# Third layer's attention: scores open the step, and probabilities are turned and used in the step that makes them

### Which function is being tuned?

```python
def _L2_xattn_ref(image_features, text_features, Wq, bq, Wk, bk, Wv, bv):
    query = jnp.einsum('bqi,ih->bqh', image_features, Wq) + bq
    key = jnp.einsum('bkt,th->bkh', text_features, Wk) + bk
    value = jnp.einsum('bkt,th->bkh', text_features, Wv) + bv
    scale = 1.0 / jnp.sqrt(jnp.asarray(HID, query.dtype))
    scores = jnp.einsum('bqh,bkh->bqk', query, key) * scale
    weights = jax.nn.softmax(scores, axis=-1)
    return jnp.einsum('bqk,bkh->bqh', weights, value)
...
    x = x + _L1_ffn_ref(_layernorm(x, axis=-1), ...)
    x = x + _L2_xattn_ref(_layernorm(x, axis=-1), ctx_768, ...)
    x = x + _L2_ffn_ref(_layernorm(x, axis=-1), ...)
```

### Which lines change?

Before the loop, group 0 gets its turned input, keys and queries, and groups 0 and 1 their statistics and normalization. In step n TensorE now runs the scores of group n, turns the input of group n+1, makes the values of group n and keys and queries of group n+1, and then, in the same step, turns the probabilities of group n and multiplies them with the values. ScalarE copies the turned input of the next group ahead of the exponential, and the next keys and queries ahead of the turned probabilities. VectorE opens the step with the two additions of group n-1, runs the whole softmax of group n, and ends with statistics and normalization of group n+2. GpSimd fetches context and takes the power for group n+2, context first. The steps are written out instead of looped. The `steps` helper wrote two steps ahead, a loop of two steps a turn, and three behind.

```diff
@@ -709,36 +709,37 @@
         v2, pT2 = work[0:S2, 512:1024], work[0:S2, 1024:1536]
 
         def attn2_pe(pe):
+
             s = s2
             phase_start(pe, PH2)
             pe.wait_ge(loads.l2, 16 * 5)
 
-            def step(n, u):
-                if within(n, 0, NG):
-                    pe.wait_ge(s.xn, n + 1)
-                    at_least(pe, s.xt_sb, n)
-                    for i in range(G):
-                        ins = pe.transpose(bank[0][:, i * P:(i + 1) * P], xn[:, i, :], ident[:, :])
-                    ins.then_inc(s.xt_ps, 1)
-                    pe.wait_ge(s.ctx, n + 1)
-                    at_least(pe, s.k_sb, n)
-                    pe.matmul(bank[2][:, 0:G * S2], l2w[0:DC, 1, :], ctx_b[:, u, :], start=True, stop=True)\
-                      .then_inc(s.k_ps, 1)
-                    pe.wait_ge(s.xt_sb, n + 1)
-                    at_least(pe, s.q_sb, n)
-                    pe.matmul(bank[1][:, :], l2w[:, 0, :], xnT[:, 0, :], start=True, stop=True).then_inc(s.q_ps, 1)
-                if within(n, 1, NG + 1):
-                    at_least(pe, s.v_sb, n - 1)
-                    for i in range(G):
-                        ins = pe.matmul(bank[3][0:S2, i * D:(i + 1) * D], ctx_b[:, 1 - u, i * S2:(i + 1) * S2],
-                                        l2w[0:DC, 2, :], start=True, stop=True)
-                    ins.then_inc(s.v_ps, 1)
-                    pe.wait_ge(s.probs, n)
-                    at_least(pe, s.pt_sb, n - 1)
-                    for i in range(G):
-                        ins = pe.transpose(bank[5][0:S2, i * P:(i + 1) * P], score[:, 1 - u, i * S2:(i + 1) * S2],
-                                           ident[:, :])
-                    ins.then_inc(s.pt_ps, 1)
+            def turn_input(m):
+
+                pe.wait_ge(s.xn, m + 1)
+                at_least(pe, s.xt_sb, m)
+                for i in range(G):
+                    ins = pe.transpose(bank[0][:, i * P:(i + 1) * P], xn[:, i, :], ident[:, :])
+                ins.then_inc(s.xt_ps, 1)
+
+            def make_keys(m):
+
+                pe.wait_ge(s.ctx, m + 1)
+                at_least(pe, s.k_sb, m)
+                pe.matmul(bank[2][:, 0:G * S2], l2w[0:DC, 1, :], ctx_b[:, m % 2, :], start=True, stop=True)\
+                  .then_inc(s.k_ps, 1)
+
+            def make_queries(m):
+
+                pe.wait_ge(s.xt_sb, m + 1)
+                at_least(pe, s.q_sb, m)
+                pe.matmul(bank[1][:, :], l2w[:, 0, :], xnT[:, 0, :], start=True, stop=True).then_inc(s.q_ps, 1)
+
+            turn_input(0)
+            make_keys(0)
+            make_queries(0)
+
+            for n in range(NG + 1):
                 if within(n, 0, NG):
                     pe.wait_ge(s.q_sb, n + 1)
                     pe.wait_ge(s.k_sb, n + 1)
@@ -747,78 +748,119 @@
                         ins = pe.matmul(bank[4][:, i * S2:(i + 1) * S2], q2[:, i * P:(i + 1) * P],
                                         k2[:, i * S2:(i + 1) * S2], start=True, stop=True)
                     ins.then_inc(s.s_ps, 1)
-                if within(n, 1, NG + 1):
-                    pe.wait_ge(s.v_sb, n)
-                    pe.wait_ge(s.pt_sb, n)
-                    at_least(pe, s.added, n - 1)
+                if within(n, 0, NG - 1):
+                    turn_input(n + 1)
+                if within(n, 0, NG):
+                    at_least(pe, s.v_sb, n)
+                    for i in range(G):
+                        ins = pe.matmul(bank[3][0:S2, i * D:(i + 1) * D], ctx_b[:, n % 2, i * S2:(i + 1) * S2],
+                                        l2w[0:DC, 2, :], start=True, stop=True)
+                    ins.then_inc(s.v_ps, 1)
+                if within(n, 0, NG - 1):
+                    make_keys(n + 1)
+                    make_queries(n + 1)
+                if within(n, 0, NG):
+                    pe.wait_ge(s.probs, n + 1)
+                    at_least(pe, s.pt_sb, n)
+                    for i in range(G):
+                        ins = pe.transpose(bank[5][0:S2, i * P:(i + 1) * P], score[:, n % 2, i * S2:(i + 1) * S2],
+                                           ident[:, :])
+                    ins.then_inc(s.pt_ps, 1)
+                if within(n, 0, NG):
+                    pe.wait_ge(s.v_sb, n + 1)
+                    pe.wait_ge(s.pt_sb, n + 1)
+                    at_least(pe, s.added, n)
                     for i in range(G):
                         ins = pe.matmul(bank[6][:, i * D:(i + 1) * D], pT2[:, i * P:(i + 1) * P],
                                         v2[:, i * D:(i + 1) * D], start=True, stop=True)
                     ins.then_inc(s.y_ps, 1)
-
-            steps(pe, step, NG + 1, 2, 3)
             phase_end(pe)
 
         def attn2_act(act):
+
             s = s2
             phase_start(act, PH2)
             act.wait_ge(loads.l2, 16 * 5)
 
-            def step(n, u):
-                if within(n, 0, NG):
-                    act.wait_ge(s.xt_ps, n + 1)
-                    at_least(act, s.q_ps, n)
-                    nc.scalar.copy(xnT[:, 0, :], bank[0][:, :]).then_inc(s.xt_sb, 1)
-                    act.wait_ge(s.k_ps, n + 1)
-                    at_least(act, s.s_ps, n)
-                    nc.scalar.activation(k2, bank[2][:, 0:G * S2], ACT.Identity, bias=l2b[:, 1:2]).then_inc(s.k_sb, 1)
-                    act.wait_ge(s.q_ps, n + 1)
-                    nc.scalar.activation(q2, bank[1][:, :], ACT.Identity, bias=l2b[:, 0:1]).then_inc(s.q_sb, 1)
-                if within(n, 1, NG + 1):
-                    act.wait_ge(s.v_ps, n)
-                    at_least(act, s.y_ps, n - 1)
-                    nc.scalar.copy(v2, bank[3][0:S2, :]).then_inc(s.v_sb, 1)
-                    act.wait_ge(s.pt_ps, n)
-                    nc.scalar.copy(pT2, bank[5][0:S2, :]).then_inc(s.pt_sb, 1)
+            def copy_input(m):
+
+                act.wait_ge(s.xt_ps, m + 1)
+                at_least(act, s.q_ps, m)
+                nc.scalar.copy(xnT[:, 0, :], bank[0][:, :]).then_inc(s.xt_sb, 1)
+
+            def copy_keys_queries(m):
+
+                act.wait_ge(s.k_ps, m + 1)
+                at_least(act, s.s_ps, m)
+                nc.scalar.activation(k2, bank[2][:, 0:G * S2], ACT.Identity, bias=l2b[:, 1:2]).then_inc(s.k_sb, 1)
+                act.wait_ge(s.q_ps, m + 1)
+                nc.scalar.activation(q2, bank[1][:, :], ACT.Identity, bias=l2b[:, 0:1]).then_inc(s.q_sb, 1)
+
+            copy_input(0)
+            copy_keys_queries(0)
+            for n in range(NG):
+                if within(n, 0, NG - 1):
+                    copy_input(n + 1)
                 if within(n, 0, NG):
                     act.wait_ge(s.shift, n + 1)
-                    e = score[:, u, 0:G * S2]
+                    e = score[:, n % 2, 0:G * S2]
                     nc.scalar.activation(e, e, ACT.Exp, scale=D ** -0.5).then_inc(s.ex, 1)
-
-            steps(act, step, NG + 1, 2, 3)
+                    act.wait_ge(s.v_ps, n + 1)
+                    at_least(act, s.y_ps, n)
+                    nc.scalar.copy(v2, bank[3][0:S2, :]).then_inc(s.v_sb, 1)
+                if within(n, 0, NG - 1):
+                    copy_keys_queries(n + 1)
+                if within(n, 0, NG):
+                    act.wait_ge(s.pt_ps, n + 1)
+                    nc.scalar.copy(pT2, bank[5][0:S2, :]).then_inc(s.pt_sb, 1)
             phase_end(act)
 
         def attn2_pool(pool):
+
             s = s2
             phase_start(pool, PH2)
             clear_last_phase(pool, PH2)
 
             def fetch(n, u):
+
                 at_least(pool, s.v_ps, n - 1)
                 pool.tensor_copy(ctx_b[:, u, :], ctxT[:, ds(n * G * S2, G * S2)]).then_inc(s.ctx, 1)
 
             fetch(0, 0)
             ln_rstd(pool, s, 0, 0, G)
-
-            def step(n, u):
-                if within(n, 0, NG - 1):
-                    ln_rstd(pool, s, n + 1, 1 - u, G)
-                    fetch(n + 1, 1 - u)
-
-            steps(pool, step, NG + 1, 2, 3)
+            fetch(1, 1)
+            ln_rstd(pool, s, 1, 1, G)
+
+            for n in range(NG + 1):
+                u = n % 2
+                if within(n, 0, NG - 2):
+                    fetch(n + 2, u)
+                    ln_rstd(pool, s, n + 2, u, G)
             phase_end(pool)
 
         def attn2_dve(dve):
+
             s = s2
             phase_start(dve, PH2)
             dve.wait_ge(loads.l2, 16 * 5)
+
             ln_stats(dve, s, 0, 0, G)
+            ln_stats(dve, s, 1, 1, G)
             ln_apply(dve, s, 0, 0, G, s.xt_ps)
-
-            def step(n, u):
-                if within(n, 0, NG - 1):
-                    ln_stats(dve, s, n + 1, 1 - u, G)
+            ln_apply(dve, s, 1, 1, G, s.xt_ps)
+
+            for n in range(NG + 1):
+                u = n % 2
                 e = score[:, u, 0:G * S2].rearrange("p (h j) -> p h j", j=S2)
+                if within(n, 1, NG + 1):
+                    dve.wait_ge(s.y_ps, n)
+                    x = X[:, (n - 1) * G:n * G, :]
```

(25 more changed lines are left out.)

### What did one profiled run look like?

How to read it: one execution, slowest core, us unless ns; L and a number is a source line. 1 busy time by engine, 2 the same in 40 slices (tenths; PEclk the granted TensorE clock), 3 DMA queues, 4 the chain that set the end, 5 groups by cost and what they waited for, 6 DMA issues and landing times.

```text
span 1609.1 us, 26695 instructions
## 1 busy us (share of the span) xinstructions
PE 1296.7 (81%) x7807; PEld 1033.0 (64%) x7808; DVE 868.6 (54%) x2396; ACT 700.6 (44%) x1677; POOL 408.4 (25%) x577
## 2 busy tenths in 40 slices
PE   7999952629997999999996899887319994787488
PEld 6999851416776999999986566555206662565346
DVE  4888765310103777777776376657402323776543
ACT  4666621214443666666662234343103332666331
POOL 1111025770003333333312000022250004665200
PEclk9999956558998999999996599977559996999679
DMA  8200010122321000000004000000021110000001
GB/s 204 86 0 0 0 40 26 40 102 83 108 85 30 14 12 11 13 13 11 11 4 164 0 9 7 3 1 24 11 90 53 41 41 23 16 15 7 1 14 39
DMA packets 56611, 58.56 MB, mean 36 GB/s; under 512 B 12673, under 2 KB 46513, under 8 KB 55409
## 3 DMA queue, kind: packets, MB, share of 16 engines
q1 hardware_dynamic: 50411, 45.26, 9.3%
q0 software_dynamic: 6144, 12.60, 2.7%
HBM read 35.98 MB, written 21.86 MB: 36 GB/s over the span
## 4 chain that ended last, share of the span: by engine, by line
PE 65%; DVE 12%; POOL 8%; issue 6%; ACT 4%; DMA 2%; DVEq 1%; POOLq 1%; SPq 0%; ACTq 0%
PE banks L375 13%; PE banks L483 7%; PE banks L498 6%; POOL slots_x L1674 5%; PE banks L1495 5%; PE banks L1956 4%; PE banks L1838 4%; PE banks L1848 4%; PE banks L1503 4%; PE banks L524 3%; PE banks L510 3%; PE banks L1974 2%; PE banks L1352 2%; ACT sb_raw L1141 1%; DVE sb_X L2087 1%
## 5 line engine op out<-in xcount | busy, mean ns | idle before, releaser
L375 PE MATMUL banks<-sb_ctxT,sb_fold 96*128 (+1 forms) x1536 | 250.3, 299 | 9.6 <-POOLq L285 9.0
L375 PEld LDWEIGHTS banks<-sb_ctxT,sb_fold 96*128 96x128 f32 x1536 | 217.0, 194 | 10.7 <-POOLq L285 9.2
L483 PE MATMUL banks<-sb_work 128*128 128x128 f32 x960 | 136.0, 278 | 2.0 <-issue 1.8
L317 POOL TENSOR_TENSOR sb_ve<-sb_mv,sb_epss 128x1 f32<-128x1 f32 (+1 forms) x104 | 20.6, 198 | 453.3 <-DVE sb_mv L312 453.3
L579 ACT COPY sb_work<-banks 128x256 f32<-128x256 f32 (+1 forms) x160 | 78.2, 489 | 106.2 <-PE banks L510 103.5
L483 PEld LDWEIGHTS banks<-sb_work 128*128 128x128 f32 x960 | 119.9, 191 | 4.8 <-issue 2.1
L1503 PEld LDWEIGHTS banks<-sb_w,sb_hid 128*128 128x128 f32 x704 | 88.7, 192 | 40.3 <-issue 26.3
L1674 POOL DMA_INDIRECT slots_x<-sb_xall,sb_raw x96 | 93.2, 970 | 82.5 <-DVE sb_raw L1753 29.4
L1495 PE MATMUL banks<-sb_xall,sb_w 128*128 (+1 forms) x224 | 111.5, 617 | 2.1 <-DVE sb_X L2060 1.2
L2087 DVE SCALAR_TENSOR_TENSOR sb_X<-banks,sb_gates,sb_X 128x128 f32 (+1 forms) x256 | 82.4, 349 | 43.7 <-PE banks L1503 29.2
L674 DVE TENSOR_REDUCE sb_top<-banks 128x6 f32<-128x462 f32 (+1 forms) x160 | 85.7, 535 | 35.1 <-PE banks L498 35.0
(11 more groups left out here) (247 smaller groups left out, 2701.6 us busy)
## 6 DMA issues: line engine op xcount, KB each, us to landing
slots_x<-sb_w SPq DMA_DIRECT2D x4, 1024.0 KB, 13.5
sb_w<-in_L_w SPq DMA_DIRECT2D x16, 256.0 KB, 3.1
sb_score<-slots_x SPq DMA_DIRECT2D x16, 256.0 KB, 2.7
slots_y<-sb_silu SPq DMA_DIRECT2D x16, 256.0 KB, 2.3
sb_raw<-in_L_w SPq DMA_DIRECT2D x1, 4096.0 KB, 14.2
sb_score<-slots_x SPq DMA_DIRECT2D x39, 64.0 KB, 1.8
slots_y<-sb_silu SPq DMA_DIRECT2D x39, 64.0 KB, 1.5
sb_fold<-in_L_w SPq DMA_DIRECT2D x1, 2048.0 KB, 19.0
```

The source lines that it names most:

```text
L375: ins = pe.matmul(dst[:, 2 * i * S2:2 * (i + 1) * S2], fold_w[:, (h + i) * P:(h + i + 1) * P], ctxT[:, ds(first_seq * S2, 2 * S2)], start= ...
L483: ins = pe.matmul(bank[7][:, 0:D], probsT[:, i * P:(i + 1) * P], vals[:, i * P:(i + 1) * P], start=(i == 0), stop=(i == a.wide // P - 1))
```

### How long did it take before?

| | |
|---|---|
| time, median of three runs | 1609.6 us |
| time of the profiled execution | 1611.05 us |
| its span | 1609.1 us |
| the phase of the change, in the trace | 1041.3 to 1111.0 us |
| busy in the whole span: TensorE, VectorE, ScalarE, GpSimd | 81%, 54%, 44%, 25% |
| granted TensorE clock, mean over the span | 0.864 |

### What was expected?

Bound by a VectorE, ScalarE and TensorE relay over eight groups; afterwards 48.6 + 14.8 = 63.4 us against 58.6, 4.8 us slower, plus 1 to 2 us for the table load: 1615.5 us, 80% range 1611.3 to 1620.5.

### Did it help?

The kernel now needs 0.6% more time.

The kernel after the change takes 1620.06 us (median of 6 runs, 1616.94 to 1621.19) against 1609.59 us before on the same chip: ratio 1.006, 95% interval 1.0045 to 1.0074, so 7.2 to 11.9 us slower. (The ratios in this text compare the runs themselves, and are not exactly the quotients of the two medians.) The profiled execution took 1619.47 us, its span 1617.5 us. Measured again on another occasion the ratio was 1.0067 (1.0043 to 1.0090).

What follows compares the result with a forecast made beforehand.

Steps and rivals of the forecast that it cites:

- The gain is there: In the eight-group stage: normalization, turning and projections leave the engine relay, since the scores can open the step.
- The wait was hidden before: VectorE's wait for GpSimd's power, about 1.4 us, lay a step away from the statistics before the change, hidden.
- Six intervals of 8.1 us: Steps with normalization: maxima to multiplication 2.72, statistics and normalization 3.95, additions 1.42 us; together 48.6 us.
- The term of 3.95 us: VectorE's statistics and normalization of one group back to back, about 1.4 us of it waiting for GpSimd's power.
- The last two intervals of 7.4 us: End of the stage, without normalization: 2.72 + 3.25 + 1.42 us each, 14.8 us together.
- term of 3.25 us: TensorE's turning and product behind VectorE's multiplication at the end of the stage, 3.25 us in each last interval.
- The table load, about 1 to 2 us: Once, the 1.28 us load falls behind the first early copy and onto the path, adding about 1 to 2 us.
- A few tenths saved by the written-out loop: The unrolled code may save a few tenths of a us at loop ends.
- the forecast's sum: The stage takes 63.4 us against 58.6, 4.8 us slower, plus about 1 to 2 us for the table load.
- The way to not slower: VectorE meets no GpSimd wait: six intervals of 6.7 us, total 1609, perhaps 1607 us; chances: same 0.15, faster 0.08.

Runs made afterwards that it cites:

- with a delay: Kernel before the change, plus eight 128x512 additions on VectorE at the end of the phase; 1617.04 us against 1610.63, ratio 1.0039 (1.0023 to 1.0055).

### Why was the prediction right in its direction, and where its sizes missed?

The forecast was 1615.5 us, 1611.3 to 1620.5, and slower; the kernel took 1620.06 us, slower, at the upper edge of the range.

The main cause of the loss is a wait of VectorE for GpSimd that the new order puts inside each step. Statistics and normalization of a group stand back to back at the end of VectorE's step, and the power -0.5 between them is GpSimd's: VectorE waits 1.40 us for it in six steps, 8.4 us in all, where the kernel before had this wait once, in the opening. The row maxima, of which each step has one, come 7.9 to 8.2 us apart, where most steps of the kernel before took 6.8. With that wait alone taken away (the power still computed, but not used) they came 6.77 us apart, the phase took 66.7 us instead of 75.75, and the kernel 1611.7 us. With the statistics made a group further ahead and everything computed the same 66.7 us came out, and 1609.9 us in all.

- *The gain is there, but VectorE's order eats it.* The forecast said that the scores would no longer wait for the work passed between VectorE, ScalarE and TensorE, and that VectorE's own chain would set the step. It held: the waits for scores fell from 19.4 us in eight steps to 4.7 us in one, and in a step in the middle the product of the values was ready 1.06 us before VectorE came to it. The Trainium skill, Perfetto Trace Analysis, section Tensor Engine Instruction, says that VectorE, ScalarE and GpSimd are strictly first in, first out. The trace agrees: the additions, whose product ended at 1067.48, started at 1068.54, behind a normalization that had itself waited 1.40 us.
- *The wait was hidden before.* The forecast said so, and the trace shows how: in one of the last steps 1.94 us lay between the end of the statistics and the normalization, filled by a wait for the scores, the row maxima and the shift. It was not a whole step, and only 0.5 us more than the 1.40 us that the power needs.
- *Six intervals of 8.1 us.* They measured 9.6, 7.9, 8.2, 7.9, 7.9 and 8.2 us, 49.6 us together against 48.6 forecast. The term of 3.95 us for statistics, wait and normalization measured 3.91 us (1064.71 to 1068.62), and its wait of about 1.4 us was 1.40 us. Just ahead of or in the two of 8.16 us TensorE's granted clock fell to 0.5 (1.2 of 2.4 GHz) for six to seven us, and the product came 0.17 us too late.
- *The last two intervals of 7.4 us.* They measured 6.77 and 8.13 us, 14.9 together against 14.8. Their term of 3.25 us, for turning the probabilities and the product behind the softmax, had been read where the clock was at 0.5 for a part of it; it measured 2.60 us at the full clock and 3.99 us mostly at 0.5. The sum was right by luck, while both members were off.
- *The table load, about 1 to 2 us.* It did come onto the path, and the first interval was 1.5 us over the forecast 8.1. But with the exponential put first in that one step the interval fell by only 0.8 us, from 9.63 to 8.85, and VectorE then waited 0.86 us for the product of TensorE, which had worked at half clock until 1057.4. The load's own share was sized too high, and the late product made up the rest; that the low clock made it late is read from the order of the rows and was not tested by itself. The Trainium skill, ScalarE: Activation LUTs, section What ACT_TABLE_LOAD costs, gives 1.28 us for the load and 1.38 us for a drain; the trace agrees on the load (1.28 us) and shows no drain in its course: the exponential starts at 1055.20, 0.01 us behind the load's end.
- *A few tenths saved by the written-out loop.* They did not show: with its loop alone written out the kernel before had a phase of 69.7 us, the same as looped.
- *The size of the whole.* This is the step that missed. The phase grew by 6.1 us, and in another execution by 5.1 us, against the 5.8 to 6.8 us of the forecast's sum, but the kernel by 10.5 us, and by 9.6 us when measured again. The forecast took the rest of the kernel as unmoved, and that its range still held, by 0.4 us, is luck and not owed to its sum. Why the medians differ by about 4 us more than the phases stays open. The longer code may have a part: written out alone, the kernel before took 0.08% more (0.03% less to 0.20% more).
- *What the traces show behind the phase.* In the first two traces, one of each kernel, 2.4 us more were lost behind the phase. The next phase's matmuls with the expert weights began 6.2 us later and ended 9.2 us later: in the kernel before TensorE's clock had risen from 0.5 to 1.0 8.8 us behind the first of them, just ahead of the third tile of tokens, and after the change it rose 16.3 us behind it, when that tile was through. The change alone does not bring this about: the kernel before with only its loop written out lost 2.1 us there as well (130.0 us against 127.9). Nor is it a cost of every execution: the changed kernel in another execution had 498.0 us behind the phase, as had the kernel before (498.1), and the kernel before with its loop written out or with a delay had 499.4 and 499.9.
- *The way to not slower.* The forecast's strongest rival was that VectorE would meet no wait for GpSimd, at 6.7 us an interval and 1609 us in all. It did not happen in this kernel; where experiments brought it about, the intervals measured 6.77 us and the kernels 1609.9 and 1611.7 us. The size agreed in part by luck: the rival took VectorE's own work for the limit, but with statistics a group further ahead VectorE was ready 0.27 us before TensorE's product, and the product set the step. Neither kernel is shown faster than before, although the phase was 3 us shorter than the 69.7 us of the kernel before. In their traces 2.8 us came back behind the phase (500.9 us against 498.1), 2.3 and 2.6 of them in the same expert matmuls: the clock rose there early, about 4.5 us behind the first of them, but TensorE then waited 3.7 and 4.4 us for the DMA of the third tile's tokens and multiplied that tile mostly at 0.5. Whether this holds for their other executions was not recorded.

### What carries over to other kernels?

When work is taken off a relay between engines, write down what is left on each in-order engine for one step, and look for a round trip to another engine (here statistics, a power elsewhere, normalization) whose two ends have come to stand next to each other: before the change the wait for the scores, the row maxima and the shift lay between them (1.94 us), and the 1.4 us cost nothing. Put the two ends further apart again, with one more buffer, before judging the new order: here that gave back the whole loss, 1620.0 to 1609.9 us, though nothing shown beyond it. And a saving of a few us in one phase of such a kernel has to be checked in the whole, as the phases behind it can take back or add as much.

### What was not expected of the hardware?

- The rest of the span behind the phase differed by up to 3 us over eight traces of kernels that are alike there: 498.0 to 501.0 us. The stretch up to the first expert matmul took 90.6 to 90.9 us in all of them, the expert matmuls 127.9 us in the kernel before and 130.0 to 130.9 in the other seven, and what follows 277.3 to 280.3.
- An early rise of TensorE's clock gained nothing in that stretch. The DMA of the third tile's tokens landed 10.0 to 11.1 us behind the first expert matmul in all eight traces; where the clock rose 3.7 to 4.6 us behind it TensorE waited 3.5 to 4.4 us for it, and was mostly back at 0.5 for the tile that came.
- TensorE's low clock hardly hurt the changed phase: two stretches of six to seven us with the granted clock at 0.5 (about 1067 to 1073.9 and 1091.0 to 1097.7) touched four intervals, of 7.90, 8.16, 7.89 and 8.16 us, where one with the full clock all through was 7.90 us, as TensorE had about 1 us of slack against VectorE's chain.
- Eight additions of 128x512 back to back on VectorE took 4.90 us in all (0.61 us each), where one alone shows 0.69 us.
